# Two mixture-of-experts stages around an attention stage: sorted rows gathered by a list of tokens in place of a scatter, a reload and blank rows

### Which function is being tuned?

```python
def _L0_ffn_ref(hidden_states, gate_w, shared_wg, shared_wu, shared_wd, exp_wg, exp_wu, exp_wd):
    xf = hidden_states.reshape(T, D)                       # T = 2048 tokens, D = 256
    scores = jax.nn.sigmoid(xf @ gate_w.T)                 # 8 experts
    topk_w, topk_idx = jax.lax.top_k(scores, 2)
    topk_w = topk_w / (topk_w.sum(axis=-1, keepdims=True) + 1e-20)
    topk_w = topk_w * 2.5
    shared_out = jax.nn.silu(xf @ shared_wg.T) * (xf @ shared_wu.T) @ shared_wd.T      # hidden 352
    h = jax.nn.silu(jnp.einsum('td,efd->etf', xf, exp_wg)) * jnp.einsum('td,efd->etf', xf, exp_wu)
    all_out = jnp.einsum('etf,edf->etd', h, exp_wd)        # hidden 176 in each expert
    picked = all_out[topk_idx, jnp.arange(T)[:, None]]
    routed_out = (topk_w[..., None] * picked).sum(axis=1)
    return (shared_out + routed_out).reshape(B, S, D)

x = L0_attn_x                                              # (4, 512, 256) float32
x = x + 0.5 * _L0_ffn_ref(_layernorm(x), ...)
x = x + _L0_attn_ref(_layernorm(x), ...)                   # 16 heads of 16, masked
x = x + 0.5 * _L0_ffn_ref(_layernorm(x), ...)
```

### What was edited?

A list of tokens, gathers into the buffers, and a first transpose within the shared tiles.

The normalised rows are stored once, in token order, to `normal_x` (two DMAs from ScalarE's queue). VectorE splits each slot into a tile and a row, and builds tables of zeros and ones in bfloat16: which row (128 wide) and which tile (40 wide) each token has, the latter also times the token's number in its block plus one, and times its block. 2 x 16 matmuls of these tables leave, for every place of the sorted order, its token. From this list come the source rows of the gathers and the goals of the stores; no blank rows and no marks are left. GpSimd gathers 16 tiles (8 pairs, into `xn` itself) ahead of the expert part, and after each of the pairs 0 to 11 has been stored it gathers another pair. The transposes of the first two pairs are put in around the last shared tile. GpSimd splits three of the resident weight pieces in place of five, and none of the expert pieces of the second stage in place of two; VectorE takes those.

```diff
-POOL_PIECES = (0, 2)
+POOL_RES = 3
...
-RW = D + 2
+RING = 8
...
-    sorted_x = [nc.dram_tensor(f"sorted_x{f}", (ROWS, RW), F32, kind="Internal").ap() for f in range(2)]
+    normal_x = [nc.dram_tensor(f"normal_x{f}", (T, D), F32, kind="Internal").ap() for f in range(2)]
...
+        t_ctx = ExitStack()
+        sb("first_pieces", [P, E // 2, EW], F32R, t_ctx)
+        row_table = sb("row_table", [P, P, NT], BF16, t_ctx)
+        tile_table = sb("tile_table", [P, 2 * NP, NT], BF16, t_ctx)
+        row_hot = sb("row_hot", [P, 2, P, NT], BF16, t_ctx)
+        tile_token = sb("tile_token", [P, 2, 2, 2 * NP, NT], BF16, t_ctx)
...
-        xn = sb("xn", [P, NT, RW], F32, ffn_ctx)
-        blank = sb("blank", [P, RW], F32, ffn_ctx)
...
-        slot1 = sb("slot1", [P, NT], U32, ffn_ctx)
-        slot2 = sb("slot2", [P, NT], U32, ffn_ctx)
-        marks = sb("marks", [P, 2 * NP, 2], F32, ffn_ctx)
+        row_of = sb("row_of", [P, 2, NT], BF16, ffn_ctx)
+        tile_of = sb("tile_of", [P, 2, NT], BF16, ffn_ctx)
+        blocks = sb("blocks", [P, 2, NT], BF16, ffn_ctx)
         goal = sb("goal", [P, 2 * NP], U32, ffn_ctx)
+        source = sb("source", [P, 2 * NP], U32, ffn_ctx)
...
-        xs = [stage[n // 2][:, n % 2 * 2 * D:(n % 2 + 1) * 2 * D].rearrange("p (c d) -> p c d", c=2) for n in range(4)]
+        xs = [xn[:, 2 * n:2 * n + 2, :] for n in range(RING)]
...
-        expert_split = ((7, 8, 9, 10, 11, 12, 13, 14), (1, 3, 7, 8, 10, 11, 13, 14))
+        expert_split = (6, 8, 9, 10, 11, 12, 13, 14)
+        TOKENS_AT = (5, 6)
...
-            sp.wait_ge(blank_set, 3)
-
-            def write_blanks(f, first, tiles):
-                sp.dma_start(sorted_x[f][bass.ds(first * P, tiles * P), :].rearrange("(r q) d -> q r d", q=P),
-                             blank[:].unsqueeze(1).to_broadcast([P, tiles, RW])).then_inc(blanked[f], 16)
-
-            write_blanks(0, 0, 2 * NP)
             for f in range(2):
                 s = FS[f]
...
@@ -415,30 +427,13 @@
...
-                sp.wait_ge(s["scattered"], 32 * NT)
-                def load(p, n):
-                    sp.dma_start(xs[n], sorted_x[f][bass.ds(p * (2 * P), 2 * P), 0:D]
-                                 .rearrange("(c q) d -> q c d", q=P)).then_inc(s["xs_in"][n], 16)
-
-                sp.wait_ge(split_exp, 2 * E * (f + 1))
-                load(0, 0)
-                load(1, 1)
-                sp.dma_start(marks[:], sorted_x[f][:, D:RW].rearrange("(r q) d -> q r d", q=P))\
-                    .then_inc(s["marks_in"], 16)
-                load(2, 2)
-                load(3, 3)
                 if f == 0:
+
+                    sp.wait_ge(split_exp, 2 * E)
                     sp.dma_start(bias_qk[:], bias_qk_in).then_inc(bias_in, 16)
                     sp.dma_start(bias_v[:], bias_v_in).then_inc(bias_in, 16)
                     sp.dma_start(bo[:], bias_o).then_inc(bias_in, 16)
-                    sp.dma_start(oT[1][:, 3, :], masks).then_inc(bias_in, 16)
-                with sp.Fori(0, LOAD_ROUNDS) as m:
-                    i = 4 * m
-                    for n in range(4):
-                        sp.wait_ge(s["ext_ps"], i + n + 1)
-                        load(i + n + 4, n)
-                    if f == 0:
-                        write_blanks(1, m * BLANK_TILES, BLANK_TILES)
+                    sp.dma_start(mask_in[:], masks).then_inc(bias_in, 16)
...
@@ -523,30 +515,36 @@
 
         @block.gpsimd
         def _(pool):
-
-            nc.gpsimd.memset(blank[:, 0:D], 0.0).then_inc(blank_set, 1)
-            nc.gpsimd.memset(blank[:, D + 1:RW], -1.0).then_inc(blank_set, 1)
+            def make_tables():
+                for table, at in ((row_table, C_ROW), (tile_table, C_TILE)):
+                    n = table.shape[1]
+                    nc.gpsimd.tensor_copy(table[:], cst[:, at:at + n].unsqueeze(2).to_broadcast([P, n, NT]))\
+                        .then_inc(tables, 1)
+
             pool.wait_ge(cst_in, 16)
-            nc.gpsimd.tensor_scalar(blank[:, D:D + 1], cst[:, C_TOKEN:C_TOKEN + 1], float(T), None, ALU.add)\
-                .then_inc(blank_set, 1)
-            for n in range(N_RES):
+            make_tables()
+            for n in range(POOL_RES):
                 pool.wait_ge(split_hi, n + 1)
                 piece_lo(nc.gpsimd, n, 0, 1)
             for f in range(2):
                 s = FS[f]
-                for n in range(N_RES + f * E, N_RES + f * E + POOL_PIECES[f]):
-                    pool.wait_ge(split_hi, n + 1)
-                    for part in range(2):
-                        piece_lo(nc.gpsimd, n, part, 2)
-                pool.wait_ge(blanked[f], 16 * LOAD_ROUNDS if f else 16)
-                pool.wait_ge(s["xn_odd"], NT // 2)
-                for n, slot in enumerate((slot1, slot2)):
-                    pool.wait_ge(s["slots"], n + 1)
-                    for i in range(NT):
+                if f == 1:
+                    pool.wait_ge(AS["done"], NT)
+                    make_tables()
+
+                def gather(p):
+                    for c in range(tiles_in(p)):
                         pool.indirect_dma_start(
-                            out=sorted_x[f], out_offset=bass.IndirectOffsetOnAxis(ap=slot[:, i:i + 1], axis=0),
-                            in_=xn[:, i, :], in_offset=None).then_inc(s["scattered"], 16)
+                            out=xs[p % RING][:, c, :], out_offset=None, in_=normal_x[f],
+                            in_offset=bass.IndirectOffsetOnAxis(ap=source[:, 2 * p + c:2 * p + c + 1], axis=0))\
+                            .then_inc(gathered[p % RING], 16)
+
+                pool.wait_ge(s["kept"], 32)
+                pool.wait_ge(s["xt_ps"], NT // 2)
                 pool.wait_ge(s["goals"], 1)
+                for p in range(RING):
+                    gather(p)
+                pool.wait_ge(s["goals"], 2)
                 for p in range(NP):
                     pool.wait_ge(s["ey_sb"], p + 1)
                     for c in range(tiles_in(p)):
@@ -554,6 +552,9 @@
                             out=token_y,
                             out_offset=bass.IndirectOffsetOnAxis(ap=goal[:, 2 * p + c:2 * p + c + 1], axis=0),
                             in_=ys[p % 2][:, c, :], in_offset=None).then_inc(s["y_out"][p % 2], 16)
+                    if p + RING < NP:
+                        pool.wait_ge(s["ext_ps"], p + 1)
+                        gather(p + RING)
                 if f == 0:
                     attention_pool(pool)
...
@@ -667,8 +667,30 @@
                 def norm_odd(q):
 
                     i = 2 * q + 1
-                    nc.scalar.activation(xn[:, i, 0:D], x[:, i, :], ACT.Identity, bias=shift[:, i:i + 1],
+                    nc.scalar.activation(xn[:, i, :], x[:, i, :], ACT.Identity, bias=shift[:, i:i + 1],
                                          scale=rstd[:, i:i + 1]).then_inc(s["xn_odd"], 1)
+
+                def keep_normal(half):
+
+                    act.wait_ge(s["xn"], (half + 1) * NT // 4)
+                    act.wait_ge(s["xn_odd"], (half + 1) * NT // 4)
+                    a, n = half * NT // 2, NT // 2
+                    act.dma_start(normal_x[f][a * P:(a + n) * P, :].rearrange("(i p) d -> p i d", p=P), xn[:, a:a + n, :])\
+                        .then_inc(s["kept"], 16)
+
...
-                    if f == 0 and q in (1, 3):
-                        piece_hi(1 + q // 2)
+                    if q in (3, 6):
+                        keep_normal(q // 5)
+                    if f == 0 and q in (1, 3, 6):
+                        piece_hi({1: 1, 3: 2, 6: 3}[q])
...
                 for i in range(NT):
+                    if i == NT - 1:
+                        x_hi(0, 0)
...
-                    if f == 0 and i in (1, 3):
-                        piece_hi(3 + i // 2)
-                    if i in expert_split[f]:
-                        piece_hi(N_RES + f * E + expert_split[f].index(i))
+                    if f == 0 and i == 1:
+                        piece_hi(4)
+                    if i in expert_split:
+                        piece_hi(N_RES + f * E + expert_split.index(i))
...
-                act.wait_ge(s["sy"], NT)
-                x_hi(0, 0)
...
@@ -1055,14 +1065,15 @@
...
-                s_up(0)
-                s_turn(0)
-                for i in range(1, NT):
-                    s_up(i)
-                    s_down(i - 1)
-                    if i == 3:
-                        find_ranks()
-                    s_turn(i)
+                def find_tokens(k):
+
+                    pe.wait_ge(s["hot"], 3 * k + 3)
+                    held = banks[:, 2, 2 * P:2 * P + 4 * NP].rearrange("p (a j) -> p a j", a=2)
+                    for i in range(NT):
+                        mm = pe.matmul(held, row_hot[:, k, :, i], tile_token[:, k, :, :, i],
+                                       start=k == 0 and i == 0, stop=k == 1 and i == NT - 1)
+                    mm.then_inc(s["tokens"], 1)
+
                 eh2 = eh[:].rearrange("p e w -> p (e w)")
```

(178 more changed lines are left out.)

62 lines of the change are left out of this document (26 added, 36 removed).

### What did one profiled run look like?

How to read it: one execution, slowest core, us unless ns; L and a number is a source line. 1 busy time by engine, 2 the same in 40 slices (tenths; PEclk the granted TensorE clock), 3 DMA queues, 4 the chain that set the end, 5 groups by cost and what they waited for, 6 DMA issues and landing times.

```text
span 657.2 us, 11330 instructions
## 1 busy us (share of the span) xinstructions
PE 522.7 (80%) x3970; PEld 430.3 (65%) x3970; DVE 410.7 (63%) x822; ACT 267.7 (41%) x432; POOL 243.9 (37%) x322
## 2 busy tenths in 40 slices
PE   0889986999972558988999988876889958999940
PEld 0479876999961435654665655545488957999930
DVE  5657763565556886656878776525577644665537
ACT  1643541333323316465456554533563422333310
POOL 0325770444451743433433222220026750444430
PEclk9889997999995776887999997978799987999985
DMA  6592776666528763473273370001013835444239
GB/s 230 160 264 88 219 211 155 188 203 207 175 74 262 97 98 50 52 98 59 41 99 56 46 99 2 4 1 48 29 39 111 234 125 108 120 128 127 81 115 326
DMA packets 63710, 79.26 MB, mean 121 GB/s; under 512 B 16428, under 2 KB 50156, under 8 KB 63660
## 3 DMA queue, kind: packets, MB, share of 16 engines
q1 hardware_dynamic: 54716, 57.79, 39.1%
q0 software_dynamic: 6816, 18.69, 7.9%
q10 hardware_dynamic: 2128, 2.10, 1.0%
HBM read 34.27 MB, written 31.34 MB: 100 GB/s over the span
## 4 chain that ended last, share of the span: by engine, by line
PE 38%; DVE 15%; POOL 5%; issue 4%; DMA 4%; ACT 3%; SPq 1%; DVEq 0%; POOLq 0%; ACTq 0%
PE banks L342 7%; PE banks L344 6%; PE banks L893 6%; PE banks L343 6%; POOL sorted_x L546 5%; DVE smax L1191 4%; PE banks L874 3%; PE banks L843 2%; DVE x L1354 2%; DVE x L1348 2%; PE banks L1084 2%; PE banks L1102 1%; DVE loT L1165 1%; DVE stats L1316 1%; DMA qst<-mT 1%
## 5 line engine op out<-in xcount | busy, mean ns | idle before, releaser
L553 POOL DMA_INDIRECT token_y<-ys,goal x78 | 75.0, 962 | 119.4 <-DVE ys L1535 107.8
L1191 DVE TENSOR_REDUCE smax<-banks 128x2 f32<-128x1024 f32 (+2 forms) x80 | 96.3, 1216 | 32.8 <-PE banks L857 32.4
L610 ACT ACTIVATE prob<-banks 128x1024 f32<-128x1024 f32 x80 | 80.2, 1026 | 33.7 <-PE banks L874 33.5
L546 POOL DMA_INDIRECT sorted_x<-xn,slot x64 | 64.8, 1013 | 25.5 <-issue 18.9
L487 POOL TENSOR_SCALAR_AFFINE_SELECT prob<-prob 128x256 f32<-128x256 f32 x96 | 36.9, 409 | 76.9 <-ACT prob L610 75.0
L342 PE MATMUL banks<-eh,exh 128*128 x156 | 55.0, 353 | 0.0
L874 PE MATMUL banks<-qst,kst 50*128 50x512 f32 (+3 forms) x256 | 40.9, 380 | 13.8 <-DVE smax L1191 11.5
L344 PE MATMUL banks<-eh,exl 128*128 x156 | 51.7, 331 | 0.0
L343 PE MATMUL banks<-el,exh 128*128 x156 | 51.7, 331 | 0.0
L342 PE MATMUL banks<-eh,ehh 128*128 x156 | 44.5, 285 | 4.6 <-DVE ehl L1528 4.6
L893 PE MATMUL banks<-prob,v 128*32 128x128 f32 (+3 forms) x512 | 44.8, 497 | 3.3 <-issue 1.4
(11 more groups left out here) (187 smaller groups left out, 1380.2 us busy)
## 6 DMA issues: line engine op xcount, KB each, us to landing
stage<-sorted_x SPq DMA_DIRECT2D x40, 256.0 KB, 3.0
stage<-w_exp SPq DMA_DIRECT2D x16, 608.0 KB, 4.5
sorted_x<-blank SPq DMA_DIRECT2D x1, 5160.0 KB, 23.0
sorted_x<-blank SPq DMA_DIRECT2D x4, 1290.0 KB, 8.2
qst<-hiT SPq DMA_DIRECT2D x32, 128.0 KB, 4.0
kst<-hiT SPq DMA_DIRECT2D x32, 128.0 KB, 6.0
eh<-token_y SPq DMA_DIRECT2D x8, 512.0 KB, 7.4
x<-x_in SPq DMA_DIRECT2D x4, 512.0 KB, 5.7
```

The source lines that it names most:

```text
L546: pool.indirect_dma_start(out=sorted_x[f], out_offset=bass.IndirectOffsetOnAxis(ap=slot[:, i:i + 1], axis=0), in_=xn[:, i, :], in_offset=N ...
L553: pool.indirect_dma_start(out=token_y, out_offset=bass.IndirectOffsetOnAxis(ap=goal[:, 2 * p + c:2 * p + c + 1], axis=0), in_=ys[p % 2][:, ...
L610: nc.scalar.activation(prob_all[:, (ROW_UNITS * g + u) % NPR, :, :], pair_of("score", g, u), ACT.Exp, scale=HD ** -0.5).then_inc(s["p"], 1)
L1191: nc.vector.tensor_reduce(dst, o, X, ALU.max).then_inc(s["mx"], 1)
```

### How long did it take before?

| | us |
|---|---|
| median of 3 runs | 655.21 |
| lowest, highest | 650.48, 659.76 |
| profiled execution, own time | 658.91 |
| its span | 657.2 |
| PE (TensorE matmul) busy | 522.7 (80%) |
| DVE (VectorE) busy | 410.7 (63%) |
| ACT (ScalarE) busy | 267.7 (41%) |
| POOL (GpSimd) busy | 243.9 (37%) |
| PE's waits for the first loads of sorted tiles, both stages | 8.7 |
| 64 scatters of rows, POOL busy | 64.8 |
| 78 stores of result tiles, POOL busy | 75.0 |

### Faster or slower?

Change in run time: +1.1%.

The changed kernel took 660.31 us (median of 20 runs, 654.9 to 666.07), the kernel before 654.13 us (median of 20, 647.24 to 664.13). The ratio is 1.0114, with a 95% interval of 1.0079 to 1.0149: slower by 6.2 us between the medians.

The account below looks back on a forecast made before the run. TensorE was taken to set the pace except at the seam between shared tiles and experts. 655.2 - 18 + 12 + 7 gave about 656, stated as 655 us, range 642 to 668 us.

Parts of the forecast that it names:

- 18 us gained at the two seams: Between shared tiles and experts: scatters, landing and reload leave TensorE's path; 5 us, 10 us and 3 us back, minus 18.
- 12 us lost in the two expert loops: Expert part: GpSimd's four indirect DMAs a pair outlast TensorE's pair; about 6 us reach TensorE each stage, plus 12.
- 7 us lost in the shared tiles: Shared tiles: VectorE's tables hold them up about 2 us, small matmuls take 1 to 2 us; plus 7 over both stages.
- a lag of about 11 us: Expert part, pairs 0 to 11: GpSimd falls behind TensorE by 0.9 to 1 us a pair, to about 11 us.
- 6 us of it at TensorE in each stage: Expert part: after store slack of some 3 us and VectorE's one more, about 6 us of GpSimd's lag reach TensorE.
- rounded the sum down: Whole kernel: the sum of about 656 us became 655 because gathers may be issued a little faster than scatters.
- 3 us for the clock and the removed blank writes: Part of the minus 18: 3 us gained from clock and removed blank writes, beside 5 and 10 us at the seams.
- the tables of 2048 elements: VectorE, tiles 3 to 5: about 2 us each, judged from 1.2 us for 1024 elements; delay shared tiles about 2 us.
- the 32 small matmuls: TensorE in the shared tiles: they take 1 to 2 us, part of the plus 7 over both stages.

Follow-up runs that it names:

- the second profile: The kernel before, unchanged, profiled once more: 652.06 us (one run), span 650.3 us.

### Why the prediction missed a slowdown of 1%

The forecast was 655 us, no change that counts. The time is 660.31 us against 654.13 us, ratio 1.0114 with an interval of 1.0079 to 1.0149. The prediction's sum had three terms: 18 us gained at the two seams (from the last shared tile to the first expert pair), 12 us lost in the two expert loops (20 pairs of sorted tiles each) and 7 us lost in the shared tiles. Beside them stands what the profile of after shows against the two profiles of the kernel before (in us):

| part | forecast | against the second profile | against the first |
|---|---|---|---|
| seams | -18 | -18.0 | -21.6 |
| expert loops | +12 | +13.5 | +12.2 |
| shared tiles | +7 | +5.5 | +6.7 |
| start to first shared product | 0 | +1.9 | +0.2 |
| attention and the turns around it | 0 | +2.0 | +0.5 |
| end | 0 | +1.7 | +1.7 |
| sum | +1 | +6.6 | -0.3 |

The second profile is the better measure. Its execution and that of after lie 2 us and 1.5 us under their medians, and at the start and the first seam its clock was granted in full, as in the profile of after, where the first profile had 0.81 and 0.59. Its sum, 6.6 us, is also near the 6.2 us between the medians.

**The main cause of the slowdown.** GpSimd became the slowest engine of the expert loop. Each pair of sorted tiles needs two indirect stores, and with the change two indirect gathers more for pairs 0 to 11; the four take 5.15 us on GpSimd, while TensorE needs 4.2 us for a pair. With only two buffers for results VectorE waits for stores, 34.3 us in all, and TensorE behind it. The loops of 78 to 80 us grew to 85.5 and 84.4 us. With the gathers of the loop left out the kernel took 643.43 us (ratio to before 0.9868), and with all gathers but four result buffers in place of two 649.06 us (ratio 0.9916, 0.9876 to 0.9956); in both, the loops were back at 78.1 to 78.4 us. The change without this one flaw is a gain of about 0.8%. That GpSimd's pace against two buffers and not the traffic was at fault is shown by the four buffers: the same 16 indirect DMAs in 20 us and 105 GB/s, and TensorE busy for 20.00 us of 20. The Trainium skill (Perfetto Trace Analysis, DMA Instruction — SWDGE (GPSIMD)) says that the window of such an instruction ends when the descriptors have been generated, and not when the data have moved; this trace agrees, as a store's 1.00 us on GpSimd is followed by 2.43 us until it has landed.

**This cause was foreseen, in kind and nearly in size.** The prediction had GpSimd at 5.1 us a pair against 4.1, a lag of about 11 us, and 6 us of it at TensorE in each stage, 12 us in all. It was 6.2 to 6.3 us in the second stage and 5.9 to 7.3 in the first, and four buffers took 11.3 us off the median. It then rounded the sum down because gathers might be issued faster than scatters. In the loop they are not: gathers and stores follow each other every 1.26 to 1.31 us, the scatters of before mostly every 1.26 to 1.27.

**The gain at the seams was foreseen and came.** The prediction took 5 us back in the first stage and 10 in the second, and 3 us for the clock and the removed blank writes. The seam of the second stage fell from 21.6 to 8.9 us, that of the first from 17.9 (14.5 in the second profile of before) to 9.0. With the early transposes put back behind the last shared tile the seams were 13.4 and 13.0 us, and 8.5 us of the gain were lost again.

**The shared tiles cost what was said, by another route and so by luck.** The prediction gave about 2 us each for the tables of 2048 elements on VectorE and 1 to 2 us a stage for the 32 small matmuls, 7 us over both stages. VectorE took 1.22 us a table; the matmuls took 2 x 2.67 = 5.3 us a stage, and issued twice they lengthened the kernel by 13.0 us, 9.9 us for their own time and the rest with a lower clock behind them, so nothing hid them. The mis-sized term is the matmuls; that the tables cost less than was said made up for part of it. The second stage's shared tiles grew by 5.7 us. The first's grew only by -0.1 to 1.0: there ScalarE waited 11.7 and 13.9 us for the expert weights in the two profiles of before, whose first load was issued there at 44.3 us (first profile), behind the one that wrote the blank rows, and at 33.7 us after, with 6.9 us of waits; this was not tested by itself. The matmuls read their weights and their moving columns 32 bytes apart; with the columns together a weight load took 100 ns in place of 148 and 16 matmuls 0.75 us in place of 2.67. The Trainium skill (Advanced Engine Details and Errata, SBUF Cachelines) says that SBUF has lines of 16 bytes, and that an access that goes to another line each time pays a penalty. By that page the 32 bytes would cost here, and the trace agrees.

**The step that failed** is what the sum left out. It counted the seams, the loops and the shared tiles, which came to +1.0 us together against the second profile of before, and put everything else at nothing without a reason; there the kernel lost 5.6 us. The loops are the largest cost, and without them the kernel would be faster than before; but they stood in the sum, and what turned no change into a slowdown is for the most part what did not.

- The start: +1.9 us, in every profile with the change. Two moves of work stand in it in the trace: GpSimd's copying of the new table, beside which a small instruction of VectorE took 0.85 us in place of 0.17, and ScalarE's high part of the 1536 wide weight piece (1.48 us), which was moved between its last two copies of transposed tiles. The first shared product came at 36.9 to 37.0 us in the four profiles with the change in which the clock from 20 to 28 us was full, against 35.1; in the two in which it was 0.85 and 0.86 it came at 38.5 and 38.7, against 36.8. No run took either move back by itself.
- The other 3.7 us, in the attention part and at the end, have no cause shown. The code there is unchanged, and over the six profiles with the change the attention part took 285.6 to 288.8 us and the end 28.6 to 30.5 us, against 286.8 to 288.3 and 28.6 in the two of before.

**What stays open.** Of the 6.2 us between the medians about 2 us at the start have their place and likely causes; for the rest outside the three counted parts the runs leave the cause open. The two variants whose loops were back at 78 us show the same gap: their medians, 643.43 us (4 runs) and 649.06 us, differ by 5.6 us though their loops do not, and in their profiles it is the start, the attention part and the end that differ, by 5.4 us. So the price of the loop is better taken from its own stretch, 12 to 13.6 us, than from the 16.9 us by which the first of them was faster.

### What carries over to other kernels?

Before work is moved to an engine with time to spare, divide its work by the pace of the stage in which it will stand: before the change GpSimd was busy for 37% of the span, and still it could not issue four indirect DMAs in a pair of 4.2 us. Where such an engine falls behind for a while only, count the buffers behind it; two more took back 11 us here. A table that TensorE reads should be laid out for TensorE, and the cost on the engine that writes it weighed against that. And when gains and losses nearly cancel, every instruction that the change moves needs a term, those at the start too: here 1.9 us lay there.

### What did the runs show of the hardware?

- An indirect DMA of 128 rows of about 1 KB costs GpSimd 1.25 to 1.31 us from one to the next (a few take up to 0.6 us more), whether it is a gather or a scatter, and in both kernels.
- bfloat16 weights and moving columns 32 bytes apart: 148 ns for a weight load and 2.67 us for 16 matmuls of 80 columns; together, 100 ns and 0.75 us.
- VectorE compares 2048 bfloat16 elements in 1.22 us when the operand that is repeated runs along the innermost dimension, and in 2.28 us when it has a stride of zero there.
- After 5.14 us of spaced matmuls (a set of 16 token matmuls issued twice) the mean granted clock over 5 us was 0.66 of 2.4 GHz, so part of it was at 1.2 GHz, although TensorE counted as busy for 5.00 us of 5.00.
- Beside GpSimd's copying of a 128x2048 table a VectorE instruction on 128x16 elements took 0.84 to 0.86 us in all six profiles with the change, and 0.17 us in the two of before, where GpSimd did not copy.
- Half of the HBM writes went away (31.34 to 16.52 MB), and a pair that waits for nothing still takes TensorE 4.2 us.
